# Token layers of a hybrid network: the narrowest block's steps placed among another block's, passes written out, and the linear attention's PSUM banks filled in groups

## What was changed

Block 5's seven steps no longer stand after all others. They are placed one after every fourth step of block 1, into PSUM columns 784 and up beside block 1's own 0 to 655, and the corner follows the last of them; the pass now ends with block 2. Block 5 and the corner are copied out after block 1. Batches after block 1 stand one step earlier to fit. The tables of places are moved accordingly; the filters skip batch 16, and the last three pairs of mixes share a batch. The passes' loop is replaced by sixteen written-out passes. In the linear attention, the four narrow tiles of pairs are laid beside each other in the two banks of `psB`, so that they are computed and read without taking turns, and the seven result tiles are made in three groups instead of alternating between two banks, each group with one addition and one reciprocal for its denominators. The pairs' batches and the results' batches are a batch apart.

```diff
-ORDER = [0, 4, 1, 3, 2, 5, 6]
+ORDER = [0, 4, 1, 5, 6, 3, 2]
...
-NS = START[6]
+SLOTS = []
+for _blk in (0, 4, 1, 3, 2):
+    for _k in range(STEPS[_blk]):
+        SLOTS.append((_blk, _k))
+        if _blk == 1 and _k % 4 == 3 and _k // 4 < STEPS[5]: SLOTS.append((5, _k // 4))
+NS = len(SLOTS)
+END = {blk: 1 + max(st for st, slot in enumerate(SLOTS) if slot[0] == blk) for blk in STEPS}
...
-BATCHES = {min(GROUP * B + GROUP - 1, NS - 1) for B in range((NS + GROUP - 1) // GROUP)}
+BATCH_AT = [4 * B + 3 if 4 * B + 3 < END[1] else 4 * B + 2 for B in range((NS + GROUP - 1) // GROUP)]
...
+def filters_in(j):
+    return j if j < 16 else j + 1
...
-              a=[batch(24, LATE), batch(25, EARLY), batch(25, LATE), batch(26, EARLY), batch(26, EARLY), batch(26, LATE), batch(26, LATE)], apart=[100, 103, 104, 107, 107, 108, 108],
-              n=[batch(27, LATE), batch(27, LATE), batch(28, EARLY), batch(28, EARLY), batch(28, LATE), batch(28, LATE), batch(29, EARLY)], npart=[112, 112, 115, 115, 116, 116, 119])
+              a=[batch(26, EARLY), batch(26, LATE), batch(27, EARLY)] + [batch(27, LATE)] * 4, apart=[106, 107, 110] + [111] * 4,
+              n=[batch(28, EARLY)] * 3 + [batch(28, LATE)] * 3 + [batch(29, EARLY)], npart=[114, 115, 118])
+PAIRS_AT = [0, 0, 0, 0, 512, 784, 928]
+LIN_AT = [0, 129, 258, 512, 641, 770, 0]
+LIN_GROUPS = [(0, 3), (3, 6), (6, 7)]
...
             prologue()
-            for b in range(3): one_pass(b, b % 2)
-            trips = (NI - 4) // 2
-            with e.Fori(0, trips) as bb:
-                one_pass(2 * bb + 3, 1, bb)
-                one_pass(2 * bb + 4, 0, bb)
-            one_pass(NI - 1, 1)
+            for b in range(NI): one_pass(b, b % 2)
             last()
...
-                    else: W(pe, eAT, i - 1, d)
-                    o = 0 if wd > 512 else 512 * (i % 2)
+                    o = PAIRS_AT[i]
...
-                    if t >= 2: W(pe, eN, t - 1, d)
+                    if t == 6: W(pe, eN, 1, d)
...
-                        if k == 0: W(pe, Sev, 0 if pos == 0 else scored(pos - 1), b)
+                        if k == 0 and blk < 5: W(pe, Sev, 0 if pos == 0 else scored(pos - 1), b)
...
-                                                    start=(r == 0), stop=(r == 31), skip_group_check=True)
+                                                    start=(r == 0 and blk != 5), stop=(r == 31), skip_group_check=True)
...
             def last_evacs(d):
                 yield -1
-                evac(5, d); evac(6, d)
+                evac(ORDER[-1], d)
...
-                for t in tiles:
-                    yield AT_LIN["npart"][t]
...
+                for g, (t0, t1) in enumerate(LIN_GROUPS):
+                    yield AT_LIN["npart"][g]
...
+                    c.link(dve.reciprocal(small[0:R, 48 + t0:48 + t1], small[0:R, 48 + t0:48 + t1]))
+                    for t in range(t0, t1):
```

More of the change, by code:

```diff
@@ L462 @@
 PER_STEP = {0: 1, 4: 2, 1: 1, 3: 2, 2: 1, 5: 5}
-START = {blk: sum(STEPS[o] for o in ORDER[:POS[blk]]) for blk in ORDER}
-NS = START[6]
+SLOTS = []
[5 more added lines that the diff above has]
+END = {blk: 1 + max(st for st, slot in enumerate(SLOTS) if slot[0] == blk) for blk in STEPS}
 NARROW_AT = 784; CORNER_AT = 928
@@ L503, in step_rows @@
     return list(range(r0, min(r0 + PER_STEP[blk], 32)))
-SLOTS = [(blk, k) for blk in ORDER[:6] for k in range(STEPS[blk])]
-assert len(SLOTS) == NS and NS % RINGS == 0
+assert sorted(SLOTS) == [(blk, k) for blk in range(6) for k in range(STEPS[blk])] and NS % RINGS == 0
 SLOT = max(filled_at(*slot) for slot in SLOTS)
@@ L530 @@
 GROUP = 4
-BATCHES = {min(GROUP * B + GROUP - 1, NS - 1) for B in range((NS + GROUP - 1) // GROUP)}
+BATCH_AT = [4 * B + 3 if 4 * B + 3 < END[1] else 4 * B + 2 for B in range((NS + GROUP - 1) // GROUP)]
+assert BATCH_AT[-1] == NS - 1 and all(END[blk] - 1 in BATCH_AT for blk in range(5))
 def batch(B, rank):
-    return min(GROUP * B + GROUP - 1, NS - 1) + rank
+    return BATCH_AT[B] + rank
+def filters_in(j):
+    return j if j < 16 else j + 1
 FIRST, EARLY, MIX, LATE, SECOND = 0.0, 0.1, 0.3, 0.5, 0.8
@@ L547 @@
 AT_NEW = {0: dict(fill=[batch(9, EARLY), batch(9, LATE)], filled=[39, 40], rowmax=41, diag=41, m=batch(10, EARLY), sub=43, exp=44, out=batch(11, EARLY), add=47),
-          1: dict(fill=[batch(20, LATE), batch(21, EARLY)], filled=[84, 87], rowmax=88, diag=88, m=batch(22, EARLY), sub=91, exp=92, out=batch(23, EARLY), add=95)}
-AT_LN = [dict(stats=28, aggr=30, norm=32, turn=batch(8, EARLY), evac=35), dict(stats=80, aggr=82, norm=84, turn=batch(21, EARLY), evac=87),
-         dict(stats=120, aggr=121, norm=123, turn=batch(31, EARLY), evac=127)]
+          1: dict(fill=[batch(22, EARLY), batch(23, EARLY)], filled=[90, 94], rowmax=95, diag=95, m=batch(24, EARLY), sub=98, exp=99, out=batch(25, EARLY), add=102)}
@@ L551 @@
+AT_LN = [dict(stats=28, aggr=30, norm=32, turn=batch(8, EARLY), evac=35), dict(stats=80, aggr=82, norm=84, turn=batch(22, EARLY), evac=90),
+         dict(stats=119, aggr=120, norm=122, turn=batch(31, EARLY), evac=126)]
 AT_MOE = dict(logits=batch(9, EARLY), bias_add=39, exp=40, rank=41, rank2=42, gate=43, turn=batch(11, EARLY), evac=47, bias=batch(12, EARLY), bias_used=51,
               y=[batch(13 + i // 2, (EARLY, LATE)[i % 2]) for i in range(14)], added=[4 * (13 + i // 2) + 3 + i % 2 for i in range(14)])
-AT_LIN = dict(q=batch(22, EARLY), zq=91, eq=92, qout=93, k=batch(23, EARLY), zk=95, ek=96, kout=97, v=batch(24, EARLY), vout=99,
-              a=[batch(24, LATE), batch(25, EARLY), batch(25, LATE), batch(26, EARLY), batch(26, EARLY), batch(26, LATE), batch(26, LATE)], apart=[100, 103, 104, 107, 107, 108, 108],
-              n=[batch(27, LATE), batch(27, LATE), batch(28, EARLY), batch(28, EARLY), batch(28, LATE), batch(28, LATE), batch(29, EARLY)], npart=[112, 112, 115, 115, 116, 116, 119])
@@ L556 @@
[L556 to L559, removed]
+AT_LIN = dict(q=batch(23, EARLY), zq=94, eq=95, qout=96, k=batch(24, EARLY), zk=98, ek=99, kout=100, v=batch(25, EARLY), vout=102,
+              a=[batch(26, EARLY), batch(26, LATE), batch(27, EARLY)] + [batch(27, LATE)] * 4, apart=[106, 107, 110] + [111] * 4,
+              n=[batch(28, EARLY)] * 3 + [batch(28, LATE)] * 3 + [batch(29, EARLY)], npart=[114, 115, 118])
@@ new lines @@
+PAIRS_AT = [0, 0, 0, 0, 512, 784, 928]
+LIN_AT = [0, 129, 258, 512, 641, 770, 0]
+LIN_GROUPS = [(0, 3), (3, 6), (6, 7)]
+AT_STU = dict(u=batch(32, EARLY), uev=130, res=batch(3, LATE), resev=16, conv=[batch(filters_in(u // 2), (FIRST, SECOND)[u % 2]) for u in range(64)],
+              conved=[int(batch(filters_in(u // 2), (0, 2)[u % 2])) for u in range(64)],
+              mix=[batch(1 + filters_in(min(m // 2, 29)) if m // 2 < 30 else 33, MIX) for m in range(64)], ar=[batch(1, EARLY), batch(17, EARLY)], out=[68, 1])
@@ L560 @@
+AT_NEXT = dict(x=[batch(26, EARLY), batch(26, LATE)], tok=[106, 107], ln=dict(stats=108, aggr=110, norm=112), t=[batch(29, EARLY), batch(29, LATE)], tev=[118, 119],
+               w=[batch(30, EARLY), batch(30, LATE)], wev=[122, 123])
 AT_MIX = [2, 34, 66, 98]
@@ L638, in token_layers @@
         pQ = Ev("qk_made", 2); zm = Ev("qk_min", 2); zexp = Ev("qk_exp", 2); qk = Ev("qk", 2); pV = Ev("v_made", 1); eV = Ev("v", 1)
-        pAT = Ev("pairs", 7); eAT = Ev("pairs_out", 7); pN = Ev("lin_out", 7); eN = Ev("lin_added", 7)
+        pAT = Ev("pairs", 7); eAT = Ev("pairs_out", 7); pN = Ev("lin_out", 7); eN = Ev("lin_added", 3)
         pU = Ev("times_turned", 2); eU = Ev("times", 1); pR = Ev("rest_turned", 1); eR = Ev("rest", 2); pF = Ev("old_turned", 4); eF = Ev("old_filled", 4); pC = Ev("filtered", 64); eC = Ev("filtered_out", 64); pZ = Ev("mixed", 64)
@@ L920, in after @@
                     if t == 0: W(pe, eAT, 7, d)
-                    if t >= 2: W(pe, eN, t - 1, d)
+                    if t == 6: W(pe, eN, 1, d)
                     for i in range(t + 1):
-                        ins = pe.matmul(psB[:, 512 * (t % 2):512 * (t % 2) + 129], AT[:, ATo[i] + 128 * (t - i):ATo[i] + 128 * (t - i) + 128], vaug[:, i, :], start=(i == 0), stop=(i == t))
+                        ins = pe.matmul(psB[:, LIN_AT[t]:LIN_AT[t] + 129], AT[:, ATo[i] + 128 * (t - i):ATo[i] + 128 * (t - i) + 128], vaug[:, i, :], start=(i == 0), stop=(i == t))
                     ins.then_inc(pN.s, 1)
@@ L1010, in body @@
                                     ins = pe.matmul(psS[32 * q:32 * q + 32, at + lo:at + hi], vhot[:, 31 - r:63 - r], ring[:, st % RINGS, c + lo:c + hi],
-                                                    start=(r == 0), stop=(r == 31), skip_group_check=True)
+                                                    start=(r == 0 and blk != 5), stop=(r == 31), skip_group_check=True)
                         ins.then_inc(s_credit, 1)
[L1013 to L1017, removed]
+                        if (blk, k) == (5, STEPS[5] - 1):
+                            W(pe, cth, 1, b)
+                            for r in range(TAIL):
```

(39 more changed lines are left out.)

## The computation

```python
# additive attention over 784 tokens: a tanh for each pair and channel
def _L2_attn_ref(B, W, v):
    Wi = jnp.einsum('bnd,ed->bne', B, W)
    scores = jnp.einsum('d,bijd->bij', v, jnp.tanh(Wi[:, None, :, :] + Wi[:, :, None, :]))
    attn = jax.nn.softmax(scores, axis=-1)
    return jnp.einsum('bij,bjd->bid', attn, B)
# causal linear attention
def _L3_attn_ref(x, W, b):
    ...
    q = jax.nn.elu(q) + 1.0
    k = jax.nn.elu(k) + 1.0
    kv_cum = jnp.cumsum(jnp.einsum('bti,btj->btij', k, v), axis=1)
    k_cum = jnp.cumsum(k, axis=1)
    num = jnp.einsum('bti,btij->btj', q, kv_cum)
    den = jnp.einsum('bti,bti->bt', q, k_cum)[..., None] + 1e-06
    return num / den
...
t = _to_tokens(x)
t = t + _L2_attn_ref(_ln_t(t), L2_attn_W, L2_attn_v)
t = t + _L2_ffn_ref(...)      # 8 experts, the best 2 of each token
t = t + _L3_attn_ref(_ln_t(t), L3_attn_W, L3_attn_b)
t = t + _L3_ffn_ref(...)      # 32 causal filters, each followed by a 128 x 128 mix
```

## The kernel as it stood

| | |
|---|---|
| time, median of 3 | 12419.64 us |
| the profiled execution: its time, and its span | 12419.25 us, 12417.5 us |
| TensorE (PE) busy | 11680.7 us, 94% |
| VectorE (DVE) busy | 11221.2 us, 90% |
| ScalarE (ACT) busy | 10972.2 us, 88% |
| mean granted TensorE clock | 0.982 |
| instructions | 297675 |

### Profiler output for the unedited kernel

The page is one execution under the profiler, slowest core; times in us unless marked ns, Lnnn a source line. Parts: engine busy times, 40 slices in busy tenths (PEclk is TensorE's granted clock), DMA queues, the critical chain, the costliest instruction groups (busy, mean ns, idle before and its releaser), DMA issues. The chain is left out here.

```text
span 12417.5 us, 297675 instructions
## 1 busy us (share of the span) xinstructions
PE 11680.7 (94%) x123040; PEld 5800.0 (47%) x123040; DVE 11221.2 (90%) x20963; ACT 10972.2 (88%) x8020; POOL 125.0 (1%) x103
## 2 busy tenths in 40 slices
PE   8999999999999999999867999999999999999999
PEld 3333333333333333333323555555555555555567
DVE  9999999999999999999898888898888888888881
ACT  8999999999999999999788888888888888888872
POOL 0000000000000000000000000000000000000000
PEclk9999999999999999999988999999999999999999
DMA  0000000000000000000010111111111111111123
GB/s 14 2 7 2 3 6 2 7 2 4 4 2 7 2 4 4 2 4 2 16 51 3 45 53 53 53 54 50 50 53 53 54 54 50 52 51 55 51 57 109
DMA packets 290050, 355.16 MB, mean 29 GB/s; under 512 B 28040, under 2 KB 242960, under 8 KB 288656
## 3 DMA queue, kind: packets, MB, share of 16 engines
q1 hardware_dynamic: 288656, 335.48, 9.3%
HBM read 314.14 MB, written 21.23 MB: 27 GB/s over the span
## 5 line engine op out<-in xcount | busy, mean ns | idle before, releaser
L276 ACT ACTIVATE c_ring<-c_xn,c_w_neg 128x1568 f32<-128x1568 f32 x3824 | 5792.1, 1606 | 279.6 <-PE c_acc L235 273.0
L235 PE MATMUL c_acc<-c_ring,c_onehot 128*32 128x392 f32 x68608 | 5763.0, 493 | 138.5 <-DVE c_ring L434 78.8
L426 DVE TENSOR_SCALAR c_ring<-c_xn,c_w 128x1568 f32<-128x1568 f32 x4752 | 4572.9, 1036 | 93.2 <-PE c_acc L235 93.1
L1429 DVE TENSOR_SCALAR t_ring<-t_proj 128x172 f32<-128x172 f32 (+8 forms) x9664 | 3738.2, 462 | 361.4 <-PE t_psS L1010 330.7
L235 PEld LDWEIGHTS c_acc<-c_ring,c_onehot 128*32 128x32 f32 x68608 | 2217.4, 110 | 3658.0 <-issue 3209.2
L1110 ACT ACTIVATE t_ring<-t_ring 128x2624 f32<-128x2624 f32 (+63 forms) x1584 | 3306.5, 2118 | 502.8 <-DVE t_ring L1429 452.8
L1010 PE MATMUL t_psS<-t_ring,t_vhot 128*32 128x272 f32 (+22 forms) x36864 | 2369.8, 406 | 379.6 <-ACT t_ring L1109 165.9
L1010 PEld LDWEIGHTS t_psS<-t_ring,t_vhot 128*32 128x32 f32 x36864 | 1026.7, 113 | 1597.1 <-issue 918.9
L967 PE MATMUL t_psC<-t_filter_work 128*128 128x392 f32 (+3 forms) x6144 | 1654.4, 405 | 0.0
L967 PEld LDWEIGHTS t_psC<-t_filter_work 128*128 128x128 f32 x6144 | 1098.8, 190 | 688.0 <-issue 173.8
L434 DVE SCALAR_TENSOR_TENSOR c_ring<-c_xn,c_w,c_ring 128x784 f32<-128x784 f32 x1280 | 1267.6, 1034 | 95.8 <-ACT c_ring L276 94.8
(11 more groups left out here) (233 smaller groups left out, 3504.0 us busy)
## 6 DMA issues: line engine op xcount, KB each, us to landing
t_filter_work<-in_toep_dram SPq DMA_DIRECT2D x256, 393.0 KB, 3.4
t_filter_work<-mix_scratch SPq DMA_DIRECT2D x512, 192.0 KB, 2.5
t_filter_work<-in_toep_dram SPq DMA_DIRECT2D x256, 197.0 KB, 3.0
t_filter_work<-mix_scratch SPq DMA_DIRECT2D x512, 64.0 KB, 1.9
mix_scratch<-t_filter_work SPq DMA_DIRECT2D x4, 2048.0 KB, 9.5
c_xin<-in_x_dram SPq DMA_DIRECT2D x8, 784.0 KB, 4.3
x_scratch<-c_x1o SPq DMA_DIRECT2D x8, 784.0 KB, 3.4
t_proj<-x_scratch SPq DMA_DIRECT2D x16, 392.0 KB, 3.9
```

The source lines that it names most:

```text
L235: mm = pe.matmul(acc[32 * g:32 * g + 32, ch, 0:HALF], onehot[:, 31 - r:63 - r], ring[:, s % RING, g, ch * HALF:(ch + 1) * HALF], start=(s ...
L276: ins = act.activation(tile4(ring[:, s % RING, g, :]), window(xn, tap), ACT.Relu, bias=w0_neg[:, tap, 4 * r + g:4 * r + g + 1])
L426: dve.tensor_scalar(tile4(ring[:, s % RING, g, :]), window(xn, tap), w0[:, tap, 4 * r + g:4 * r + g + 1], 0.0, ALU.subtract, ALU.max).then ...
L1429: ins = dve.tensor_scalar(ring[:, st % RINGS, o + q * w:o + (q + 1) * w], proj[:, 128 * blk + first:T], proj[:, i:i + 1], None, ALU.add)
```

## A guess before measuring

TensorE was taken to set the pace in the token layers, VectorE and ScalarE close behind; 7 us (boundary) and 2 us (linear attention) make 9 us per pass, times 15, 135 of 12419.64: 12285 us, 8 in 10 between 12195 and 12385.

## Timing with the edit

The edit saved 1.2% of the run time.

| | before | after |
|---|---|---|
| time, median | 12420.58 us (12418.51 to 12423.34, 4 runs) | 12277.21 us (12275.0 to 12279.19, 4 runs) |
| ratio | | 0.9884, 95% interval 0.9867 to 0.9902 |
| granted TensorE clock, mean | 0.982 | 0.986 |

A forecast was written before the change was run, and what follows sets the result against it.

The forecast's parts named there:

- The boundary: At the pass boundary, block 5's lump starves TensorE; 7 of 12.4 us idle time and clock shortfall come back per pass.
- Room in block 1: Among block 1's steps TensorE is full, ScalarE has 4.6 and VectorE 3.1 us free in 25; the lump's sums fit.
- Spreading: Block 5's steps, spread among block 1's, fit beside TensorE's unchanged work; part of the 7 us counted per pass.
- The linear attention: In the linear attention, pairs and copies grouped by bank, a batch apart, bring back 2 of 7.9 us per pass.
- The passes written out: At every second pass a jump is saved, 2.4 us of VectorE, counted as nothing beyond the pass boundary's own idle time.
- The way to the other side: In block 1 VectorE can't take 12.8 us, ScalarE's tanhs come later: 3 us lost per pass, 12465 us; slower 0.08.

## Review

### Why the prediction was right

The forecast was 12285 us, 135 less than before, and 12277.2 us were measured, 143 less. The main cause is where block 5's seven steps stand. At the end of the pass they gave VectorE 12.8 us of work, ScalarE 10.7 and TensorE 6.7, and TensorE stood idle for 8.95 us of 37, at a granted clock of 0.86 and 0.93; among block 1's steps TensorE has enough of its own to do meanwhile. With the loop and the old linear attention kept, the placement alone brought 12423.1 down to 12339.6 us; with the passes written out and the new linear attention in both kernels it brought 12379.8 down to 12277.2. The time in us of all eight combinations:

| | loop, old linear attention | written out, old | loop, new | written out, new |
|---|---|---|---|---|
| block 5 at the boundary | 12420.6 | 12396.2 | 12416.4 | 12379.8 |
| block 5 in block 1 | 12339.6 | 12326.6 | 12284.0 | 12277.2 |
| less by | 81 | 70 | 132 | 103 |

The kernel before was timed beside each of them and gave 12420.4 to 12423.3 us, so these differences are good to some 3 us. The batches and tables that were moved to make room in block 1 are always part of the placement; what they are worth by themselves no run shows.

- **The boundary.** Forecast: of 12.4 us of idle time and clock shortfall in a pass, 7 come back. Measured: 4.6 to 8.8 us in each of 15 boundaries by the table, and 6.8 with the other two changes in both kernels. There the idle time at the boundary fell from 7.6 us in 49 to 4.2 in 48 and the granted clock rose from 0.93 to 1.00; 3.4 us of idle time and, as an estimate, 3.4 us of clock (49 x 0.07) make up the 6.8. So this step held in its mechanism and in its size. The 20.2 us of tanhs that the forecast set beside the lump are those of thirteen steps in that window; 10.7 us of them are block 5's. Forecast, too, that the next pass would wait some 2 us for the last block's copy: 2.1 us.
- **Room in block 1.** Forecast: the lump's sums and tanhs fit there. For TensorE this holds: with all seven steps together in the middle of block 1 it was busy for all of the 48 us around them. For VectorE it was tight: the forecast took 3.1 us free in 25 from one stretch, and over the whole of block 1 there were 10.9 us for 12.8 us of sums. At the turn to the next block, which the prediction did not read, TensorE's idle time went from 4.53 to 5.76 us of 25, with VectorE 24.7 and 24.6 us busy. Moving twelve additions in a pass from VectorE to ScalarE took out 52 us more, to 12224.8 us. As the choice of the place the step holds: put among block 2's steps instead, where the linear attention runs, the kernel took 12415.0 us, no gain at all, and 35 us more than with block 5 left at the boundary (12379.8).
- **Spreading.** Forecast as if one step behind every fourth was what did it. With the seven steps together in the middle of block 1 the time was 12297.1 us: the spreading is worth 20 us, the place by itself some 80 (12379.8 to 12297.1, the other two changes in both).
- **The linear attention.** Forecast: 2 us in a pass, 30 in all. With block 5 at the boundary the new form was worth 4 us (12416.4, within the measurement) or, with the passes written out, 16; with block 5 in block 1 it was worth 56 and 49 (taken out of the kernel after: 12326.6). So its worth depends on what stands around it. The old form stood at slightly other places in the runs with block 5 in block 1, which is part of the 56 and 49 us; how large a part is open, and so is why the gain in the kernel before is given back in the next stretch. The guess that its results were read too early there fell: with the reads one and two steps later, the kernel was slower, at 12434.4 us.
- **The passes written out.** Forecast as nothing beyond the boundary's own idle time. Alone they gave 24 us (12396.2): every second pass was up to 4.7 us longer, where the loop jumps. With block 5 in block 1 the loop costs 13 us, and 7 with the new linear attention too (12284.0). So the jump and the lump covered part of the same idle time, as the prediction had it, and either one removed gets that part; but "nothing" was too little.
- **The way to the other side** was that VectorE can't take the lump in. In block 2 something of that kind happened: TensorE waited 5.2 us at the boundary for score copies that VectorE reached late, and 4.3 us for its copies in the linear attention, where 3.7 and 2.9 us had been. That these waits are the whole loss is not shown.

That the sum came within 8 us is partly luck. Taken one after another, the written-out passes gave 24 us where nothing was forecast, the linear attention 16 where 30 was, and the placement 103 where 105 was. Alone the three give 81 to 83, 4 and 24 us, some 110 together, for 143 with all three: the placement and the new linear attention each make the other worth more.

### What to carry to other kernels

Work that keeps the other engines busy and leaves the limiting engine little to do belongs beside steps in which the limiting engine has enough work of its own. Whether the engines that have to take it in have the room must be read over the whole stretch and the one behind it, not from one row: the same seven steps were worth 70 to 132 us in one block and cost 35 in another. When a wait is taken away and the time stays, look for the engine that is full there, since the wait may only have moved; take work from that engine rather than reorder it (52 us less, where two kernels that only made copies earlier gained nothing and lost 28 us). Measure parts in both kernels, before and after: a part that was worth 4 us in one was worth 49 in the other.

### What the runs showed of the hardware

A loop's jump cost 24 us in six trips of two passes, 4 us each, while little work was queued for TensorE at that point; 13.1 us of it were seen as six stands of VectorE without any wait, the longest 2.8 us, and none was left with the passes written out. With block 1's steps taking in the lump, and so full steps on both sides of the jump, the same loop cost 13 us, and 7 with the new linear attention as well, a little over 1 us a trip.

VectorE takes its instructions in their order, and that showed as a wait on another engine: TensorE stood 6.34 us for a copy of 0.15 us that was behind 14 additions (4.66 us) and five other copies. The Trainium skill (TensorE: Matmul & The Clock Gate, the table at its head) gives VectorE's queue as a strict first-in-first-out; the trace agrees, the copy starts only when the additions are through.
